# Query blocks of both batches in turn, VectorE ahead of GpSimd in the experts, and the first maxima units inside the last chunk

### What is the reference?

```python
h = hashed_embedding(x)                            # two gathered rows per token, weighted and summed
h = h + causal_linear_attention(layernorm(h))      # 8 heads, (r Q r^T masked) (E r)
x = rmsnorm(layernorm(h)) ; softmax attention      # 4 heads of 16, 2 key heads, rotary, causal; x + y @ wo.T
weights = top_2_of_8(softmax(rmsnorm(x) @ router_w.T))
out = sum_e weights[:, e] * ((silu(flat @ w1[e].T) * (flat @ w3[e].T)) @ w2[e].T)   # hidden 170
h = h + x + out
```

### What does the change do?

The order of the query blocks goes from 0, 1, 2, 3, 7, 6, 5, 4 to 0, 4, 1, 5, 2, 6, 3, 7, so that their reach goes 0, 0, 1, 1, 2, 2, 3, 3. The logits and shares are kept in this order, and the top two is done in three groups (four blocks, two, two), only the last of them beside expert tiles. The units of the first block are computed during and right after the last chunk, and 12 instead of 8 units of later blocks stand ahead of the first step. The input, the rotated sum and the low parts of the last blocks move from VectorE and ScalarE to GpSimd, and the last block's own pieces to later steps. A block's three maxima rows go out in one DMA. In the experts VectorE multiplies silu with the second gate first, and GpSimd multiplies the share in after it; TensorE waits for VectorE's product before it writes a pair of gate banks again.

```diff
-        BLOCKS = [*range(BPS), *reversed(range(BPS, NBLK))]
+        BLOCKS = [b for k in range(BPS) for b in (k, BPS + k)]
...
-        EARLY = 8
+        EARLY = 12
+        FROM_CHUNKS = (2, 4, 6, 8)
...
-        WIDE = LAST[NBLK // 2 - 1] + 1
+        WIDE = LAST[NBLK - 2] + 1
...
-                give(u, (6, 7, 4, 5)[u % 4] if u < U_END[0] else (3, 4, 5)[u % 3])
+                give(u, u % 2 if u < FROM_CHUNKS[2] else u % 4 if u < U_END[0] else (3, 4, 5)[u % 3])
...
+        GROUPS = [(0, BPS), (BPS, NBLK - 2), (NBLK - 2, NBLK)]
...
-        LAST_BLOCK_EVENTS = [("last_input", {"dve": 0}), ("last_turn", {"pe": 1, "act": 2}),
-                             ("last_qk", {"pe": 3, "dve": 4}), ("last_rotated", {"pe": 4, "dve": 5}), ("last_high", {"act": 6, "dve": 7}),
-                             ("last_v", {"pe": 5, "act": 6}), ("last_middle", {"act": 8, "dve": 9})]
+        LAST_BLOCK_EVENTS = [("last_input", {"pool": 0}), ("last_turn", {"pe": 8, "act": 8}),
+                             ("last_qk", {"pe": 13, "dve": 14}), ("last_rotated", {"pe": 19, "dve": 20, "pool": 20}), ("last_high", {"act": 21, "pool": 21}),
+                             ("last_middle", {"act": 23, "pool": 23}), ("last_v", {"pe": 32, "act": 32})]
...
-                for g in range(3):
-                    act.dma_start(Qs[KSC + g:KSC + g + 1, BLOCKS[j], :, :].rearrange("p h (i t) -> p (h i) t", t=P),
-                                  mrow[g * NH * TPB:(g + 1) * NH * TPB, :]).then_inc(m_in, 16)
+                act.dma_start(Qs[KSC:KROWS, BLOCKS[j], :, :].rearrange("g h (i t) -> g (h i) t", t=P),
+                              mrow[:, :]).then_inc(m_in, 16)
...
+                if n == NBLK - 1:
+                    pe.wait_ge(consts_ok, at(0))
+                    pe.wait_ge(om_ok, at(n, 2, 2))
+                    max_units(0, FROM_CHUNKS[0])
                 first_states(n, 1)
                 if n:
                     v_products(n - 1)
+                if n == NBLK - 1:
+                    max_units(FROM_CHUNKS[0], FROM_CHUNKS[1])
                 second_states(n, 1)
                 from_chunk(n, 1)
...
+            max_units(FROM_CHUNKS[1], FROM_CHUNKS[2])
             output(NBLK - 1)
+            max_units(FROM_CHUNKS[2], FROM_CHUNKS[3])
             turn_output(NBLK - 1)
...
+            max_units(FROM_CHUNKS[3], U_END[0])
...
-                pool.wait_ge(sg_ok, at(q))
+                pool.wait_ge(hu_ok, at(q))
                 pool.wait_ge(shares_ok, at(n))
-                wait(pool, hh_ok, at(q - 2))
-                tt(sgs[:, q % 2, :], sg[:, q % 2, :], share_tiles[n], ALU.mult).then_inc(sgs_ok, 1)
+                wait(pool, w2_done, at(q - SLOTS))
+                tt(hh_tiles[q % SLOTS], hu[:, q % HU, :], share_tiles[n], ALU.mult).then_inc(hh_ok, 1)
...
                 dve.wait_ge(gu_ps, at(q))
-                dve.wait_ge(sgs_ok, at(q))
-                wait(dve, w2_done, at(q - SLOTS))
-                v.tensor_tensor(hh[:, q % SLOTS, :], sgs[:, q % 2, :], bank[2 * (q % GATES) + 1], ALU.mult).then_inc(hh_ok, 1)
+                dve.wait_ge(sg_ok, at(q))
+                wait(dve, hh_ok, at(q - HU))
+                v.tensor_tensor(hu[:, q % HU, :], sg[:, q % 2, :], bank[2 * (q % GATES) + 1], ALU.mult).then_inc(hu_ok, 1)
...
-                wait(pe, hh_ok, at(q - GATES))
+                wait(pe, hu_ok, at(q - GATES))
```

More of the change, by code:

```diff
@@ L110, in program @@
         qh = products[:, 0:NPAIR, :]
-        last_hT = products[:, 0, :]
+        last_hT = products[:, NBLK - 1, :]
         Gs = products[:, NPAIR:, :].rearrange("p a (b t) -> p (a b) t", b=2)
@@ L158, in program @@
         spread = [hn[:, :, :], t2[:, :, :, :].rearrange("p t s c -> p t (s c)")]
-        sg, sgs, hh = pexp[:, 0, 0:2, :], pexp[:, 0, 2:4, :], pexp[:, 1, :, :]
-        SLOTS = NH
+        sg = pexp[:, 0, 0:2, :]
+        hu = emb[:, :, :, :, :].rearrange("p r t s c -> p r (t s c)")
+        hh_tiles = [pexp[:, 1, s, :] for s in range(NH)] + [pexp[:, 0, s, :] for s in (2, 3)]
+        HU, SLOTS = RING, len(hh_tiles)
         GATES = 3
@@ L214, in program, with batch_blocks, places @@
         U_END = [sum(1 for u in UNITS if u[0] <= j) for j in range(NBLK)]
-        EARLY = 8
+        EARLY = 12
+        FROM_CHUNKS = (2, 4, 6, 8)
         QUERY_BANK = (2, 6)
+        def batch_blocks(i):
+            return BLOCKS[i] // BPS * BPS
+        def places(i):
+            return slice(i * TPB, (i + 1) * TPB)
         def tiles(i):
@@ L363, in program @@
             put("turn", i, pe=g, dve=g + 1)
-        put_x(BPS, put_y(BPS))
-        put("x_norm", BPS + 1, pool=put_y(BPS + 1))
-        put_norm(NBLK - 2)
+        for i in range(BPS, NBLK - 1):
+            kept = put_x(i, put_y(i))
+            if i == GROUPS[1][1] - 1:
+                put("top_logits", 1, dve=kept)
+                put("top_exp", 1, act=kept + 1)
+                for d, name in enumerate(TOP_TWO):
+                    put(name, 1, dve=kept + 3 + d)
         FINISH_AT = 5
@@ L375, in beside @@
                 TILE_EVENTS[engine][g].append((name, i))
[L377 to L388, removed]
+        beside("norm", 7, pe=1, dve=1)
+        beside("y_turn", 7, pe=3, act=3)
+        beside("y_product", 7, pe=4)
+        beside("y_sum", 7, dve=4)
+        beside("root", 7, pool=4)
+        beside("x_norm", 7, dve=7)
+        beside("x_turn", 7, pe=10, act=10)
+        beside("x_product", 7, pe=12, act=12)
+        beside("top_logits", 2, dve=14)
+        beside("top_exp", 2, act=15)
         for d, name in enumerate(TOP_TWO):
-            beside(name, 1, dve=24 + d)
-        for i, turn_at in ((4, 34), (5, 36), (6, 37), (7, 39)):
-            beside("spread", i, dve=turn_at - 3)
+            beside(name, 2, dve=17 + 3 * d)
+        for i, spread_at, turn_at in ((4, 11, 15), (5, 15, 21), (6, 38, 41), (7, 43, 46)):
+            beside("spread", i, dve=spread_at)
             beside("turn", i, pe=turn_at, act=turn_at)
         for n in range(1, NBLK):
-            beside("finish", n - 1, pe=n * NKT + FINISH_AT, dve=n * NKT + FINISH_AT - 1)
+            beside("finish", n - 1, pe=n * NKT + FINISH_AT, dve=n * NKT + FINISH_AT)
         @block.sync
@@ L511, in x_norm, with last_input, last_sum, last_high @@
                 tt(h, x, h, ALU.add).then_inc(xh_ok, 1)
-            does = {"x_norm": x_norm, "root": root}
+            def last_input(n):
+                block = slice(n * TPB, (n + 1) * TPB)
+                pool.wait_ge(squared, at(n))
+                nc.gpsimd.tensor_scalar(st[:, 3, :], st[:, 3, :], 1.0 / C, None, ALU.mult)
+                nc.gpsimd.tensor_scalar(st[:, 5, :], st[:, 4, :], float(C) ** -3, EPS_LN, ALU.mult, ALU.add)
+                nc.gpsimd.tensor_scalar(st[:, 6, :], st[:, 4, :], (1.0 + EPS_RMS) * float(C) ** -3, EPS_RMS * EPS_LN, ALU.mult, ALU.add)
+                pool.drain()
+                tt(xc[:, :, :], h_all[:, block, :], bcast(st[:, 3, :], C), ALU.add)
+                tt(st[:, 5:7, :], st[:, 5:7, :], mhalf[:, :].unsqueeze(2).to_broadcast([P, 2, TPB]), ALU.pow)
+                pool.drain()
+                wait(pool, hT_ps, at(n - 1))
+                tt(hn[:, :, :].rearrange("p t (s c) -> p t s c", s=2), xc[:, :, :].unsqueeze(2).to_broadcast([P, TPB, 2, C]),
+                   st[:, 6, :].unsqueeze(2).unsqueeze(3).to_broadcast([P, TPB, 2, C]), ALU.mult).then_inc(hn_ok, 1)
+                tt(x_all[:, block, :], xc[:, :, :], bcast(st[:, 5, :], C), ALU.mult).then_inc(last_x_ok, 1)
+            def last_sum(n):
+                pool.wait_ge(rope_ok, at(n, 2, 2))
+                tt(rp[:, 0, :], rp[:, 1, :], rp[:, 2, :], ALU.add).then_inc(sum_ok, 1)
+            def last_high(n):
+                pool.wait_ge(hi_ok, at(n))
+                tt(rp[:, 3, :], rp[:, 0, :], qkp[:, 0, :], ALU.subtract).then_inc(r1_ok, 1)
+            def last_middle(n):
+                pool.wait_ge(mid_ok, at(n))
+                tt(qkp[:, 2, :], rp[:, 3, :], qkp[:, 1, :], ALU.subtract).then_inc(parts_ok, 1)
+            does = {"x_norm": x_norm, "root": root, "last_input": last_input, "last_rotated": last_sum,
+                    "last_high": last_high, "last_middle": last_middle}
+            last_sum(NBLK - 2)
+            last_high(NBLK - 2)
+            last_middle(NBLK - 2)
+            pool.drain()
             for found in EVENTS["pool"]:
@@ L701, in _ @@
                 act.wait_ge(gu_ps, at(q))
-                wait(act, sgs_ok, at(q - 2))
+                wait(act, hu_ok, at(q - 2))
                 a.activation(sg[:, q % 2, :], bank[2 * (q % GATES)], ACT.Silu).then_inc(sg_ok, 1)
-                if j == 2 and n:
+                if n and j == 3 - n % 2:
                     finish_copy(n - 1)
@@ L877, in post_rotate @@
                 dve.drain()
-                rotated_sum(n)
+                if n < NBLK - 2:
+                    rotated_sum(n)
             def last_rotate(i):
@@ L899, in rest_of_middle @@
                 dve.drain()
[L901 to L925, removed]
```

(90 more changed lines are left out.)

50 lines of the change are left out of this document (23 added, 27 removed).

### What did one profiled run look like?

One profiled execution on the slowest core, in us unless ns is written; L12 is line 12 of the kernel. 1 busy time (PEld: TensorE's weight loads), 2 busy tenths in 40 slices (PEclk: granted clock), 3 DMA queues, 4 the chain that ended last, 5 costly groups with the idle time before them and its releaser, 6 DMA issues.

```text
span 622.4 us, 10708 instructions
## 1 busy us (share of the span) xinstructions
PE 538.9 (87%) x3640; PEld 224.1 (36%) x3640; DVE 414.1 (67%) x802; ACT 305.6 (49%) x630; POOL 228.9 (37%) x236
## 2 busy tenths in 40 slices
PE   0289998998767979898999999999899989999996
PEld 0145555555322323243334333344333322332331
DVE  6457888888587879887886766865146458444443
ACT  2045555555312435555765776867643343434432
POOL 6776777740000000101010010010166655687774
PEclk9999999999956989899999999999999999999999
DMA  3410333333210001000000000000000000000000
GB/s 74 95 19 13 96 92 88 97 88 84 83 41 1 2 1 52 8 1 2 1 2 1 2 1 2 2 2 1 2 0 2 9 1 9 9 9 9 6 4 17
DMA packets 18791, 15.98 MB, mean 26 GB/s; under 512 B 10161, under 2 KB 15025, under 8 KB 18737
## 3 DMA queue, kind: packets, MB, share of 16 engines
q1 hardware_dynamic: 14896, 13.05, 7.6%
q0 software_dynamic: 3072, 2.14, 2.4%
q10 hardware_dynamic: 768, 0.10, 0.1%
HBM read 11.77 MB, written 3.41 MB: 24 GB/s over the span
## 4 chain that ended last, share of the span: by engine, by line
issue 56%; PE 20%; POOL 18%; DVE 3%; POOLq 2%; ACT 1%; DVEq 0%; ACTq 0%
PE ps L1447 11%; POOL emb L467 10%; PE ps L1460 7%; POOL embw L462 5%; POOL pexp L524 1%; DVE pexp L1108 1%; POOLq L505 1%; POOL rr L509 1%; PE ps L1467 1%; POOL h_all L511 1%; PE ps L1372 0%; ACT pexp L703 0%; PE ps L1382 0%; DVE tk L1039 0%; ACT hT L697 0%
## 5 line engine op out<-in xcount | busy, mean ns | idle before, releaser
L685 ACT ACTIVATE pexp<-ps 128x512 f32<-128x512 f32 (+3 forms) x320 | 155.8, 537 | 110.2 <-PE ps L1309 53.8
L934 DVE TENSOR_REDUCE mxc<-ps 128x1 f32<-128x512 f32 (+3 forms) x280 | 173.9, 670 | 53.3 <-PE ps L1278 34.5
L1278 PE MATMUL ps<-Ks,Qs 96*128 96x512 bf16 (+3 forms) x320 | 108.9, 368 | 16.2 <-DVE mxc L934 13.4
L1309 PE MATMUL ps<-Qs,Ks 99*128 99x512 bf16 (+3 forms) x320 | 108.5, 356 | 5.1 <-ACT pexp L685 3.7
L1108 DVE TENSOR_TENSOR pexp<-pexp,ps 128x512 f32<-128x512 f32 x88 | 60.5, 687 | 77.3 <-POOL pexp L524 54.3
L499 POOL TENSOR_SCALAR var<-var 128x4 f32<-128x4 f32 x8 | 1.5, 193 | 292.3 <-DVE var L979 292.3
L703 ACT ACTIVATE pexp<-ps 128x512 f32<-128x512 f32 x88 | 52.3, 597 | 89.6 <-PE ps L1447 86.3
L1447 PE MATMUL ps<-products,w 64*128 64x512 f32 x352 | 93.8, 631 | 2.0 <-DVE pexp L1108 2.0
L1324 PE MATMUL ps<-pexp,Vn 128*32 128x512 f32 (+3 forms) x640 | 77.6, 558 | 1.2 <-ACT hT L643 0.7
L467 POOL DMA_INDIRECT emb<-table,rows x64 | 63.4, 990 | 19.5 <-issue 19.5
L524 POOL TENSOR_TENSOR pexp<-pexp,rp 128x512 f32<-128x512 f32 x44 | 55.6, 1274 | 36.1 <-ACT pexp L703 27.1
(11 more groups left out here) (182 smaller groups left out, 609.6 us busy)
## 6 DMA issues: line engine op xcount, KB each, us to landing
Qs<-qk_parts SPq DMA_DIRECT2D x48, 64.0 KB
qk_parts<-qkp SPq DMA_DIRECT2D x8, 288.0 KB, 2.5
csb<-cos SPq DMA_DIRECT2D x8, 192.0 KB, 2.8
csb<-sin SPq DMA_DIRECT2D x8, 192.0 KB, 2.9
Ks<-qk_parts SPq DMA_DIRECT2D x48, 32.0 KB
emb<-table,rows POOLq DMA_INDIRECT x64
out<-fin SPq DMA_DIRECT2D x8, 128.0 KB, 1.9
w<-w SPq DMA_DIRECT2D x2, 352.0 KB, 5.4
```

The lines of the kernel that those rows point to most:

```text
L685: a.activation(pexp[:, g % 2, h, off:], score_bank(g, h)[:, off:], ACT.Exp, scale=float(HD) ** -0.5).then_inc(exp_ok, 1)
L934: v.tensor_reduce(mxc[:, h:h + together, t, c], unit_bank(u)[:, 0:together * w].rearrange("p (h s) -> p h s", s=w), AX, ALU.max).then_inc( ...
L1278: last_mm = mm(dst, Qs[0:KSC, BLOCKS[j], h + i, t * P:(t + 1) * P], Ks[0:KSC, j // BPS * BPS + c, (h + i) // 2, 0:w], start=True, stop=(c ...
L1309: last = mm(dst[:, off:], Ks[:, i // BPS * BPS + s // TPB, h // 2, s % TPB * P:(s % TPB + 1) * P], Qs[:, BLOCKS[i], h, off:], start=True, ...
```

### How fast was the old version?

| | before |
|---|---|
| time, median of 3 | 624.43 us (624.06 to 626.44) |
| profiled execution | 624.18 us, span 622.4 us |
| TensorE (PE) busy | 538.9 us, 87% |
| VectorE (DVE) busy | 414.1 us, 67% |
| ScalarE (ACT) busy | 305.6 us, 49% |
| GpSimd (POOL) busy | 228.9 us, 37% |
| mean granted clock of TensorE | 0.974 |

### What was predicted before the run?

The prediction took TensorE, 87% busy, to bound nearly all of the kernel. It summed 624.4 - 9 (passage to attention) - 4 (experts) + 5 (ScalarE at attention's end) to about 616 us, with 604 to 627 us holding it 8 times in 10.

### What happened to the run time?

Change in run time: -6.1%.

| | before | after |
|---|---|---|
| time, median (4 runs each, together) | 624.24 us | 585.18 us (585.15 to 590.49) |
| ratio | | 0.9392, 95% interval 0.9333 to 0.9451 |
| span of the profiled execution | 622.4 us | 583.4 us |
| first score product | 180.8 us | 178.0 us |
| first gate product of the experts | 451.5 us | 435.4 us |

The kernel is 6.1% faster, 39 us, where 8 us were forecast. The landmarks split the 39.0 us of the two spans: the first score starts 2.8 us earlier, the steps from it to the first gate product take 257.4 us instead of 270.7 (13.3 less), the experts from the first to the last gate product take 138.9 us instead of 161.7 (22.8 less), and the 0.1 us that is left lies behind them.

What follows compares the result with a forecast made beforehand.

Steps and rivals of the forecast that it cites:

- TensorE bounds nearly all of the kernel: Whole kernel: TensorE 87% busy with unchanged column work, so only its idle or slow-clock time can be won.
- VectorE reads the banks one GpSimd step earlier: Experts: VectorE reads the banks 1.27 us earlier; little can show, as TensorE idles little; 4 us of gain counted.
- 9 us from the passage to attention: Chunks to attention: TensorE's waits for maxima and their rows, and its slow clock, shrink; 9 us of gain.
- fewer units for the second block and pieces taken off VectorE: Attention's start: second block needs 11 more units instead of 27, GpSimd takes last block's input; part of the 9 us.
- +5 us for ScalarE in the last steps: End of attention: full steps without units cost ScalarE 2.40 us against TensorE's 1.95 us; 5 us lost over twelve.
- The strongest way to the other side: First sixty steps: all units there make VectorE the limit, TensorE's clock falls; gain gone, 630 us; slower given 0.14.

### Why was the prediction wrong?

The direction was right, the size was not: 616 us were forecast, with a range of 604 to 627 us, and the kernel took 585.18 us. The main cause of the gain is the expert stage, 22.8 of 39 us, where 4 us had been counted. Three things made it together: VectorE multiplies ahead of GpSimd, the down products are issued later, and an order of the blocks with a long one at the end, with the side work placed anew, leaves the norm and products of one block beside the tiles instead of those of two or three. The new expert loop put into the kernel before (the first two, with six buffers instead of four) shortens the stage from 161.7 to 153.8 us and the kernel to 615.39 us. The rest of the change takes the stage to 138.9 us. The attention makes up the other 16.1 us, where 9 us of gain and 5 us of loss had been counted: 13.3 us in its steps and 2.8 us in a first score that starts earlier.

**The step that failed: TensorE bounds nearly all of the kernel, being 87% busy, so the change could win only what it idles or runs slowly.** In the experts TensorE was idle 5.6 of 161.7 us before and 1.0 of 138.9 us after. That is 4.7 us less, close to the 4 us that were counted. The other 18.1 us came out of its busy time, 156.07 against 137.94 us, at a granted clock of 1.00 in both and with nearly the same instructions (620 records against 602). So the busy time held waits. A pair of down products that took 1.08 us when nothing held it was counted busy for 1.54 us when one of its weight loads stood 0.28 us for VectorE. All the down products were busy 56.6 us before and 46.4 us after, the gate products 93.8 and 90.2 us, and fewer other matmuls stand in the stage. The pace shows it too: up to 531 us ten tiles or fewer passed in 20 us, and twelve or thirteen later in the same kernel. The sum of the weight loads' waits for other engines does not: it was 39.3 us before and 39.8 us after, and only the longest wait fell, from 2.4 to 1.2 us. The Trainium skill says in "Perfetto Trace Analysis", section "Identifying the Most-Contended Engine", that matmul busy share is a poor measure of how near TensorE is to its limit. The traces here agree: the share in the experts was 97% before and 99% after, while the stage became 14% shorter.

**That VectorE reads the banks one GpSimd step earlier, and that little of it can show, missed what decides it.** The later down products, which came with the change, were not weighed at all. The swap of the two products alone made the kernel before slower, 629.95 us, with experts of 168.0 us: the down product right behind a pair of gates then waits for GpSimd (34.1 us in all), and the next gates stand behind it. With the down products issued one tile or more later and six buffers, the same swap in the same kernel takes 615.39 us. In the kernel after, the swap undone gives 597.66 us, and the down products as early as before give 599.06 us, with stages of 151.1 and 152.8 us against 138.9. So each of the two is worth 12 to 14 us once the other is there; the kernel after with neither was not run. The Trainium skill, "TensorE: Matmul & The Clock Gate", section "Step-by-step: what each phase is for", says that matmuls stay in program order and only weight loads are pulled ahead. The 6.3 us that the swap alone cost agree with it: a down product that isn't ready holds the gates behind it.

**What the order of the blocks does to the experts was not in the sum.** The old order ends with the short blocks, so norms, products or routers of three blocks and a top two of sixteen tiles stand beside the first expert tiles. The new order ends with a block of sixteen steps, during which the blocks ahead of it are finished. This and what else the kernel after has beyond the new expert loop were worth 14.9 us of the stage. Taking turns between the batches is no part of it: with the blocks in the plain order 0 to 7 the stage takes 138.8 us. In the kernel before with the new loop, leaving out the top two of the second batch took VectorE's work in the experts from 86.74 to 76.96 us and the stage from 153.8 to 147.2 us, so this piece is at most 6.6 of the 14.9 us. How the other 8.3 us divide was not shown: the rest of the side work, its placement, and the last down product of each block in two halves are all in it.

**"9 us from the passage to attention" was placed wrongly.** The prediction put the gain of the attention mainly where it begins. The first score came only 2.8 us earlier. The maxima units computed during the last chunk fit that: without them the first score starts 3.1 us later and the kernel took 588.05 us, though its runs overlap those of the kernel after. The steps gained 13.3 us, by the count of TensorE's records nearly all in the first 120 us: in these it got through 755 records instead of 630, and after them the kernel before spent 150.7 us on 1029 records and the kernel after 137.4 us on 921, at about the same pace. In the first 120 us TensorE was idle 16.7 us before and 9.1 us after, and in the first two stretches of 40 us its clock was 0.83 and 0.91 before, 0.91 and 0.96 after. By the prediction's own measure (busy time by the missing share of the clock) the clock gave back about 4 us, an estimate from these rows. The reasons given, fewer units for the second block and pieces taken off VectorE, are not shown in either part: with the blocks in plain order, and so the crowd of units back, the steps take 257.8 us, and with the last block's pieces back at the first steps 257.9 us, against 257.4 us. With the same 61 maxima, the first eight steps took 52.5 us before and 41.0 us in the plain order, at a clock of 0.84 and 0.89; 4.0 us of that are the last block's matmuls, which the second kernel does later. That the two burdens cost only when they meet fits this, and is not shown. What is shown is that neither alone is the cause, so the cause of the 13.3 us stays open.

**"+5 us for ScalarE in the last steps" was mis-sized.** It took 4 x 0.601 us for a step, the mean length of an exponential, but exponentials overlap. The row it was read from has 157 of them in 85.1 us, 0.54 us each, which gives 2.17 us for a step and 2.6 us for twelve. In the kernel after 11 of them in a row take 5.79 us, so one starts every 0.52 us. By that a full step costs ScalarE 2.08 us against the 1.95 us of TensorE, and twelve steps 1.6 us, an estimate. This is the row of the kernel after's timeline in the last block (start, length, engine, line, count):

```profile
409.87 5.79 ACT L733 ACTIVATE pexp<-ps 128x512 f32<-128x512 f32 x11
```

**The strongest way to the other side did not come.** It was that VectorE, with all units in the first sixty steps, would become the limit and bring TensorE's clock down again. VectorE was busy 52.72 us of the 60 us from 300 to 360 us, yet TensorE was busy 56.22 us there, at a clock of 1.00.

### What carries over to other kernels?

Judge whether TensorE is full by how many of its products pass in a stretch, compared with the best stretch of the same loop, before concluding that a change can only win idle time. A busy sum can hold waits, and the summed waits of the weight loads can stay the same while the stage gets shorter. When a product is handed over later in a chain, look at where its consumer stands in the in-order queue: here the earlier release of a buffer paid only with the consumer moved back as well. Where a queue of side work is left for the last stage, an order that ends with a long piece gives time to finish most of it beside that piece.

### What did the runs show of the hardware that was not expected?

TensorE's busy total depends on how its work is spaced: the 352 records of the same gate products were busy 93.8 us before and 90.2 us after, and a pair of down products took 1.08 us or, with a wait inside, 1.54 us. ScalarE's exponentials of 512 columns are 0.601 us long each and start 0.52 us apart when nothing holds them. The granted clock was 0.84 over the first 52.5 us of the steps before, where TensorE was idle 9.5 us in many short waits. In the kernel after it was 1.00 from 190 to 220 us, where TensorE was busy 28.1 of 30 us, and 0.83 once more from 220 to 230 us, where it was busy 8.5 of 10 us.
